# Latent attention: eight staging transfers of q issued by SyncE on a semaphore of their own

## The edit

The eight transfers of the first pair's q for head 1 and half 1 of the tokens are taken out of GpSimd's list and put into SyncE's, between the first pair's k and the second pair's k. They count on a new semaphore, `late_q_staged`, and the unit that reads them waits for that one. SyncE waits ahead of them for the zeroed buffer and for all low parts. The counts of `q_staged` that later pairs wait for are adjusted.

```diff
--- before.py
+++ after.py
@@ -2012,6 +2012,7 @@
             first_q_staged = [at.sem("first_q_staged0"), at.sem("first_q_staged1")]
             q_staged = [at.sem("q_staged0"), at.sem("q_staged1")]
             second_q_staged, half_q_staged = at.sem("second_q_staged"), at.sem("half_q_staged")
+            late_q_staged = at.sem("late_q_staged")
             scores_made, maxed, exped = at.sem("scores_made"), at.sem("maxed"), at.sem("exped")
             t_made, t_read_act, t_read_dve = at.sem("t_made"), at.sem("t_read_act"), at.sem("t_read_dve")
             ctx_made, ctx_read, inverted = at.sem("ctx_made"), at.sem("ctx_read"), at.sem("inverted")
@@ -2049,6 +2050,10 @@
                     for kind, low in enumerate((nope_low, rope_low)):
                         sp.wait_ge(low, 2 * half + 1)
                         stage_k(sp, 0, half_cols(half), first_staged if half == 0 else staged[0], (kind,))
+                sp.wait_ge(zeroed, 2)
+                sp.wait_ge(nope_low, 4)
+                sp.wait_ge(rope_low, 4)
+                stage_q(sp, 0, 1, half_cols(1), late_q_staged)
                 stage_k(sp, 1, slice(0, T), staged[1])
                 for p in range(2, PAIRS):
                     sp.wait_ge(scores_made, (p - 1) * PUNITS * QT)
@@ -2110,10 +2115,10 @@
                         pe.wait_ge(staged[0], STAGED)
                         pe.wait_ge(half_q_staged, STAGED)
                     elif n == PAIR + 1:
-                        pe.wait_ge(q_staged[0], STAGED)
+                        pe.wait_ge(late_q_staged, STAGED)
                     elif n % PUNITS == 0 and p:
                         pe.wait_ge(staged[p % 2], (p // 2 + 1) * STAGED)
-                        pe.wait_ge(q_staged[p % 2], ((p // 2 + 1) * PAIR - 1) * STAGED)
+                        pe.wait_ge(q_staged[p % 2], (p // 2 * PAIR + p % 2) * STAGED)
                     for qt, done in zip(ORDER, WITH):
                         if n:
                             pe.wait_ge(exped, (n - 1) * QT + done)
@@ -2177,7 +2182,6 @@
                 for kind, low in enumerate((nope_low, rope_low)):
                     pool.wait_ge(low, 4)
                     stage_q(pool, 0, 0, half_cols(1), half_q_staged, (kind,))
-                stage_q(pool, 0, 1, half_cols(1), q_staged[0])
                 stage_q(pool, 1, 0, slice(0, T), second_q_staged)
                 stage_q(pool, 1, 1, slice(0, T), q_staged[1])
                 for p in range(2, PAIRS):
```

## What the kernel has to compute

```python
def _L2_attn_ref(x, W_kvD, W_qD, W_kU, W_vU, W_qU, W_rk, W_rq, W_o):   # x: (2, 512, 256), H = 16, DH = 16
    kv_d, q_d = lin(x, W_kvD), lin(x, W_qD)
    k_c, q_c, v = lin(kv_d, W_kU), lin(q_d, W_qU), lin(kv_d, W_vU)
    k_r, q_r = rope_interleaved(lin(x, W_rk)), rope_interleaved(lin(q_d, W_rq))
    k = jnp.concatenate([k_c.reshape(B, T, H, hd2), k_r.reshape(B, T, H, hd2)], axis=-1)
    q = jnp.concatenate([q_c.reshape(B, T, H, hd2), q_r.reshape(B, T, H, hd2)], axis=-1)
    v = v.reshape(B, T, H, DH)
    scores = jnp.einsum('bqhd,bkhd->bhqk', q, k) * scale
    scores = jnp.where(causal[None, None], scores, -jnp.inf)
    probs = jax.nn.softmax(scores, axis=-1)
    attn = jnp.einsum('bhqk,bkhd->bqhd', probs, v).reshape(B, T, C)
    return lin(attn, W_o)
```

## The kernel as it stood

| | |
|---|---|
| median of 3 runs | 1541.53 us (1538.05 to 1546.26) |
| the profiled execution | 1542.18 us, span 1540.4 us, granted clock 0.979 |
| busy: PE, PEld, DVE, ACT, POOL | 1464.5, 1226.6, 1050.2, 862.9, 550.7 us |
| latent attention, score products | first at 765.9 us, last at 883.1 us of the span |
| q transfers (line 2041, GpSimd) | 144, 504/511/577 ns each (min/median/max) |
| k transfers (line 2034, SyncE) | 72, 507/591/3604 ns each |

### Profiler output for the unedited kernel

How to read it: one execution, slowest core, us unless ns; L and a number is a source line. 1 busy time by engine, 2 the same in 40 slices (tenths; PEclk the granted TensorE clock), 3 DMA queues, 4 the chain that set the end, 5 groups by cost and what they waited for, 6 DMA issues and landing times. The chain is left out here.

```text
span 1540.4 us, 26988 instructions
## 1 busy us (share of the span) xinstructions
PE 1464.5 (95%) x9488; PEld 1226.6 (80%) x9502; DVE 1050.2 (68%) x2019; ACT 862.9 (56%) x1962; POOL 550.7 (36%) x610
## 2 busy tenths in 40 slices
PE   9799989999999999999889999899999999997987
PEld 7678878888889878888566668688888888886976
DVE  3774556576676555444769874688888888887985
ACT  3533345665665433333577745666666766666754
POOL 0145544273353054545677353111011111101590
PEclk9899999999999999999999989999999999999999
DMA  4231102000001362330456330200000000000000
GB/s 163 84 103 55 55 14 64 1 20 20 0 1 43 104 167 81 103 89 28 92 83 76 42 75 1 70 11 21 21 0 20 20 10 10 20 1 36 23 1 28
DMA packets 70053, 71.56 MB, mean 46 GB/s; under 512 B 26104, under 2 KB 59224, under 8 KB 69968
## 3 DMA queue, kind: packets, MB, share of 16 engines
q1 hardware_dynamic: 64416, 64.73, 15.4%
q0 software_dynamic: 4704, 4.40, 2.4%
q10 hardware_dynamic: 848, 1.31, 0.2%
HBM read 59.77 MB, written 1.21 MB: 40 GB/s over the span
## 5 line engine op out<-in xcount | busy, mean ns | idle before, releaser
L2794 ACT ACTIVATE diff_att_probs<-psum,diff_att_neg_max 128x512 f32<-128x512 f32 x256 | 174.4, 696 | 24.0 <-DVE diff_att_neg_max L2864 24.0
L2864 DVE TENSOR_REDUCE diff_att_neg_max<-psum 128x2 f32<-128x1024 f32 x128 | 153.2, 1219 | 24.2 <-PE psum L2684 24.2
L1564 POOL TENSOR_TENSOR gqa_att_probs<-gqa_att_probs,gqa_att_inv_sum 128x128 f32<-128x128 f32 (+3 forms) x128 | 88.3, 722 | 142.9 <-DVE gqa_att_inv_sum L1733 142.9
L2705 PE MATMUL psum<-x_feat,diff_att_mixed_t 128*128 128x128 f32 x1024 | 126.4, 277 | 0.9 <-ACT diff_att_mixed_t L2800 0.8
L2705 PEld LDWEIGHTS psum<-x_feat,diff_att_mixed_t 128*128 128x128 f32 x1024 | 123.1, 194 | 4.5 <-issue 1.9
L596 POOL TENSOR_TENSOR ahead_w_hi<-ahead_w,ahead_zeros 128x512 fp32r<-128x512 f32 x16 | 16.7, 1042 | 272.0 <-DMA ahead_w<-in_L_attn_Wv 272.0
L1172 POOL TENSOR_TENSOR top_scaled<-top_scaled,top_wb 128x512 f32<-128x512 f32 x48 | 65.2, 1365 | 85.2 <-DVE top_scaled L1148 79.1
L1678 ACT ACTIVATE gqa_att_probs<-psum,gqa_att_neg_max 128x128 f32<-128x128 f32 (+3 forms) x128 | 66.5, 525 | 44.4 <-DVE gqa_att_neg_max L1727 44.4
L2876 DVE SCALAR_TENSOR_TENSOR diff_att_mixed<-diff_att_probs,diff_att_ratio 128x512 f32<-128x512 f32 x128 | 87.7, 749 | 1.1
L1148 DVE TENSOR_TENSOR top_scaled<-top_gate,psum 128x512 f32<-128x512 f32 x48 | 32.9, 687 | 78.0 <-PE psum L97 56.2
L1122 ACT ACTIVATE top_gate<-psum 128x512 f32<-128x512 f32 x48 | 28.6, 597 | 101.6 <-PE psum L97 101.5
(11 more groups left out here) (486 smaller groups left out, 4887.0 us busy)
## 6 DMA issues: line engine op xcount, KB each, us to landing
top_wb<-top_w_dram SPq DMA_DIRECT2D x16, 384.0 KB, 4.0
golden_wb<-golden_w_dram SPq DMA_DIRECT2D x8, 512.0 KB, 4.7
top_wb<-top_w_dram SPq DMA_DIRECT2D x16, 256.0 KB, 4.0
mla_att_k_feat<-mla_att_parts SPq DMA_DIRECT2D x56, 64.0 KB, 4.7
mla_att_q_own<-mla_att_parts POOLq DMA_DIRECT2D x112, 32.0 KB, 3.6
ahead_w_nat<-in_L_ffn_w SPq DMA_DIRECT2D x16, 192.0 KB, 3.0
ahead_w_nat<-in_L_ffn_v SPq DMA_DIRECT2D x16, 192.0 KB, 4.5
top_down_w<-in_L_ffn_w SPq DMA_DIRECT2D x1, 3072.0 KB, 12.2
```

The source lines that it names most:

```text
L1564: last = nc.gpsimd.tensor_tensor(tile, tile, inv_sum[:, s, qt:qt + 1].to_broadcast([P, (qt + 1) * P]), ALU.mult)
L2705: last = nc.tensor.matmul(bank[6][:, qt * P:(qt + 1) * P], mixed_t[:, u % 2, kt, qt * P:(qt + 1) * P], v_tok[:, head, b * QT + kt, :], sta ...
L2794: last = nc.scalar.activation(probs[:, qt, m, :], bank[2 * (qt % 2) + m], ACT.Exp, bias=neg_max[:, qt, m:m + 1], accum_out=row_sum[:, qt, ...
L2864: nc.vector.tensor_reduce(neg_max[:, qt, :], psum[:, 2 * (qt % 2):2 * (qt % 2) + 2, :], AX.X, ALU.max, negate=True).then_inc(maxed, 1)
```

## Expected

TensorE was taken to wait for staged q and k, not arithmetic; the fourth unit's 1.0 us is swallowed by the fifth's wait, whose 0.85 us gain passes through, giving 1540.7 us, range 1536.5 to 1545.0.

## On the chip

Slower: a run takes 0.67% more time than it did.

The changed kernel takes 1552.58 us (median of 6 runs, 1549.30 to 1554.78), the kernel before 1541.11 us (6 runs, 1538.05 to 1546.26). The ratio is 1.0067, with a 95% interval of 1.0051 to 1.0083: slower by 0.7%, where 1540.7 us was forecast and slower by over 0.5% had been given a chance of 0.05. The profiled execution is the fastest of the six, 1549.3 us with a span of 1547.5 us. Times inside the layer are from one profiled execution of each kernel.

A forecast was written before the change was run, and what follows sets the result against it.

The forecast's parts named there:

- The fourth unit: Latent attention's opening: its score product could start near 775.9 us, 1.0 us earlier, with q landing in 2.3 to 2.5 us.
- What the fifth unit waits for: Opening of the latent attention: its wait passes from q to k, gaining 0.85 us of the 4.7 us both waits show.
- When k comes: SyncE's second-pair k transfers: moved back 4.7 us at 0.59 us each, last starting at 778.2, landing 3.5 us later, at 781.7.
- The other way that the forecast named: Second pair's k, competing with GpSimd's earlier transfers, lands in 8 us, not 3.5; kernel ends 3.7 us later, at 1545.2.
- Passing through to the end: After the fifth unit: no later transfer falls short by much, so the 0.85 us gain should reach the kernel's end.

## Looking back

### Why the prediction was wrong

**Main cause.** The kernel became 11.5 us slower because its SyncE transfers of k now run beside GpSimd's long transfers of q and are slowed by them. The latent attention works its heads in pairs, each pair in four units of score products, and the fifth unit opens the second pair. The change makes GpSimd skip eight issues, so it begins the second pair's full-length q transfers (all 1024 tokens, 32 KB, rows of 4 KB) 4 us earlier in the layer, and the third pair's behind them; and it delays SyncE's full-length k transfers for the second pair by eight issues. The second pair's k issues used to start before the first of GpSimd's full-length transfers; now they run side by side, and SyncE's issues are held up: their starts spread over 11.4 us where seven undisturbed steps take 4.1. The fifth unit starts 10.1 us later, counted from the layer's first product, and with the slower clock behind that wait the layer takes 10.7 us more, nearly all of the 11.5 us by which the median rose. Two kernels show it. With GpSimd held back until k had landed, the k issues behind the same eight q took 0.59 us and landed in 2.4 us (the kernel took 1548.40 us, since then q came late). With no q on SyncE at all, but SyncE's k of the second pair made to wait until GpSimd had come to its full-length q, the k issues took up to 4.05 us and the kernel 1556.75 us, against 1541.42 for the kernel before. How much of it is the second pair's q and how much the third pair's wasn't separated.

**The fourth unit: right in number by luck.** It was to start near 775.9 us, 1.0 us earlier, and it started at 775.93. But the layer began 2.6 us earlier in the profiled execution (744.0 in place of 746.6). Counted from there, the forecast was 775.9 - 746.6 = 29.3 us, the kernel before has 30.3 and the changed one 31.9: 1.6 us later and not 1.0 earlier. Its last q was issued by SyncE at 771.3 and the unit started 4.6 us behind that, where 2.3 to 2.5 us of landing had been forecast. With GpSimd held back until k had landed, the unit started 774.21 - 744.3 = 29.9 us after the first product, and only 0.4 us were gained.

**What the fifth unit waits for: right in kind.** The forecast said that its wait would pass from q to k, and it did.

**When k comes: wrong, and this is the step that failed.** The forecast took 0.59 us for each issue of SyncE and 3.5 us for k's landing, as they had been while GpSimd sent mostly half-length q, and put k's arrival at 781.7 us, 781.7 - 746.6 = 35.1 us behind the layer's first product. It came 10.9 us later than that, at 46.0. The eight q ahead took 0.77 us each, so that the first k was issued at 772.69 - 744.0 = 28.7 in place of 769.4 + 4.7 - 746.6 = 27.5, 1.2 us; the eight k issues spread over 11.4 us in place of 4.1, another 7.3; the last landed in 5.9 us in place of 3.5, another 2.4. The first term isn't the overlap's: with GpSimd held back the eight q took 6.00 us, hardly less than 6.14. The other two sizes had been treated as properties of the transfer; they depend on what the other queue sends. The trace of before had the right row, the last five k issues of the third pair, between 780.7 and 789.0 us beside full-length q, with a median of 2.39 us and 7.0 us to landing, passed over because nothing waited for them.

**The other way that the forecast named: right in direction, too small.** It let the second pair's k land in 8 us behind an undisturbed issue, for 1545.2 us. The landing stayed below that, at 5.9; it left out that the issues themselves are held up, 7.3 of the 10.9 us by which k missed its time.

**Passing through to the end: right within what the runs can tell.** From the sixth unit to the last score product both kernels take 95.4 us (883.1 - 787.67, 891.2 - 795.78), so nothing later in the layer was short of a transfer. From the layer's first product to its last score product it is 136.5 us before, and 147.2 in the changed kernel, 143.9 with GpSimd held back until k had landed, 141.9 with the second pair's q sent in halves of the tokens, 153.1 with no q on SyncE and its k held back, and 147.4 with k ahead of q on SyncE (891.2 - 744.0, 888.2 - 744.3, 890.5 - 748.6, 901.2 - 748.1, 893.4 - 746.0). That is 10.7, 7.4, 5.4, 16.6 and 10.9 us more, and the medians rose by 11.5, 7.0, 5.3, 15.3 and 11.3 us. What follows the layer took 657.3 us before and 654.9 to 658.1 in the five other traces; with one profiled execution of each, a gain of 1 or 2 us there can't be told from the scatter.

**What issuing from two engines saves.** SyncE's queue moved 14 packets a microsecond beside GpSimd's full-length transfers and 46 alone, and its issuing time grew from 0.59 to as much as 4.05 us. The Trainium skill, "DMA: Bandwidth & Descriptors", section "Issuing engines are not separate DMA queues", says that transfers of all issuing engines interleave on the same 16 DMA engines, and that issuing from several at once only saves the sequencer's time. The first half agrees with this case. Of the second, not even that time was saved: SyncE's eight k starts took 7.3 us more than undisturbed ones, where GpSimd was spared 4.0.

### What to carry to other kernels

Moving transfers to a queue with free issue time also moves everything behind them, on both queues: draw both queues' new schedules and look for transfers of large rows that now overlap. Take issue and landing times from a stretch in which the other queue sends what it will send after the change, even if nothing waited there. Compare two traces from the first instruction of the stage, and not from the start of the span: here the layer began 2.6 us earlier in one of them, which made a unit that was late look early. A queue's spare time is measured in what it can move beside the other, not in issues.

### What the runs showed of the hardware that was not expected

- SyncE's issue is elastic. In the kernel with no q on SyncE and its k held back until GpSimd sent full-length q, the first four full-length k issues (64 KB each) took 0.51 to 0.59 us though GpSimd was already sending; the next four took 2.14, 2.76, 3.64 and 4.05 us, the last two shown below. So it looks as if some transfers are taken in ahead, and an issue then goes as fast as the queue drains. With eight q ahead, in the changed kernel, it was the third k issue that was first held for over 1 us, and the last q before it took 1.38; this fits, but what sets that depth wasn't tried.
- With GpSimd silent, the eight k issues took 0.60 us at most and landed in 2.3 to 2.5 us. But one of the eight q issues ahead of them took 1.24 us, begun at 770.2, 2.9 us after the start of GpSimd's last issue (row below). So an issue of SyncE can be held up with no other engine sending.
- A q transfer of eight partitions cost SyncE 0.62 us to issue where a k transfer of sixteen cost 0.59; held up, each lasted up to about 4 us (3.99 with k ahead of q on SyncE, 4.05 with k held back).
- With GpSimd's full-length transfers beside it, SyncE's queue fell from 46 to 14 packets a microsecond while the 16 DMA engines were busy for only 64% of the time. Why it gets so little there wasn't tried and stays open.
- The GpSimd issues had a median of 0.51 us in all traces and none took over 0.58, so their issue times show nothing of the interference.

SyncE's eight q issues in the kernel with GpSimd held back until k had landed (ns min/median/max), then, in the timeline of the kernel with k held back (start, duration), the two of SyncE's k issues of the second pair that took longest:

```profile
L2042 SPq DMA_DIRECT2D mla_att_q_own<-mla_att_parts x8: 624/625/1237, 766.8 to 772.2; - x8
```
```profile
784.34 3.64 SPq L2034 DMA_DIRECT2D mla_att_k_feat<-mla_att_parts  x1
...
788.02 4.05 SPq L2034 DMA_DIRECT2D mla_att_k_feat<-mla_att_parts  x1
```
